# Decoder kernel: layer-1 attention with the queries ahead of a four-lane mix, and one copy of layer-0 attention moved to ScalarE

## The diff under test

In layer-0 attention the copy of the turned probabilities of group 1 from PSUM goes from VectorE to ScalarE, behind the exponentials of group 2. In layer 1 TensorE's body has the queries' transposes of the next entry ahead of the mix, as soon as the first half of the exponentials is done; the mix waits for both halves and, in the cross attention, takes the four lanes in turn. VectorE's last step on an entry (`norm_x`) goes one entry later, behind the next row maximum. The loop over pairs begins one entry later, so that `age` can tell the first two entries from the rest.

```diff
@@ -525,6 +525,7 @@
                     small_exp(b - 1)
                 exps(b, 1)
                 exps(b, 2)
+                pT_out(b, 1)
                 if not last:
                     new_values(b + 1)
                     gate_exp(b + 1)
@@ -705,7 +706,6 @@
                 row_max(b, 2)
                 if not last:
                     qkv_out(b + 1)
-                pT_out(b, 1)
                 if not first:
                     normalise(b - 1)
                 row_max(b, 3)
@@ -1760,13 +1760,14 @@
 
 def over_pairs_ahead(eng, n, far, body):
 
-    body(0, 0, True, far)
-    pairs = (n - 1 - far) // 2
-    with eng.Fori(0, pairs) as i:
-        body(2 * i + 1, 1, False, far)
-        body(2 * i + 2, 0, False, far)
-    for b in range(2 * pairs + 1, n):
-        body(b, b % 2, False, min(far, n - 1 - b))
+    body(0, 0, 0, far)
+    body(1, 1, 1, far)
+    pairs = (n - 2 - far) // 2
+    with eng.Fori(1, pairs + 1) as i:
+        body(2 * i, 0, 2, far)
+        body(2 * i + 1, 1, 2, far)
+    for b in range(2 * pairs + 2, n):
+        body(b, b % 2, 2, min(far, n - 1 - b))
 
 
 def layer1_cross(nc, G):
@@ -1894,7 +1895,7 @@
                 if causal and b:
                     head_gains(b - 1)
 
-            def body(b, par, first, left):
+            def body(b, par, age, left):
                 if left >= 1 and not causal:
                     take_ctx(b + 1)
                 v_out(b)
@@ -1904,7 +1905,7 @@
                     if left >= LEAD:
                         head_gains(b + LEAD)
                 else:
-                    if not first:
+                    if age:
                         rsqrt_var(b - 1)
                     residual(b)
 
@@ -1990,21 +1991,16 @@
 
             def mix(b):
                 pe.wait_ge(s.v_ready, b + 1)
-                pe.wait_ge(s.exped, 2 * (b + 1) - 1)
+                pe.wait_ge(s.exped, 2 * (b + 1))
                 if causal:
                     for n in range(GROUP):
-                        if n == GROUP // 2:
-                            pe.wait_ge(s.exped, 2 * (b + 1))
                         mm = pe.matmul(cols_ps[lane(n), 0, :], v_aug[:, n, :], probs[:, n].rearrange("p c t -> p (c t)"),
                                        start=True, stop=True, skip_group_check=True)
                 else:
-                    for half in range(2):
-                        if half:
-                            pe.wait_ge(s.exped, 2 * (b + 1))
-                        for c in range(GROUPS):
-                            for n in (2 * half, 2 * half + 1):
-                                mm = pe.matmul(cols_ps[lane(n), 0, c * P:(c + 1) * P], v_aug[:, n * GROUPS + c, :], probs[:, n, c, :],
-                                               start=True, stop=True, skip_group_check=True)
+                    for c in range(GROUPS):
+                        for n in range(GROUP):
+                            mm = pe.matmul(cols_ps[lane(n), 0, c * P:(c + 1) * P], v_aug[:, n * GROUPS + c, :], probs[:, n, c, :],
+                                           start=True, stop=True, skip_group_check=True)
                 mm.then_inc(s.mixed, 1)
 
             def turn_back(b):
@@ -2028,31 +2024,34 @@
             queries(0, 0)
             keys(0, 0)
 
-            def body(b, par, first, left):
+            def body(b, par, age, left):
                 if left >= LEAD:
                     pe.wait_ge(s.xT_ready, b + LEAD + 1)
                     pe.wait_ge(s.taken if causal else s.qk_ready, b + LEAD)
                 score(b, par)
-                if not first:
+                if left >= 1:
+                    if age:
+                        pe.wait_ge(s.exped, 2 * b - 1)
+                    queries(b + 1, 1 - par)
+                if age:
                     mix(b - 1)
                 if left >= 1:
-                    queries(b + 1, 1 - par)
                     keys(b + 1, 1 - par)
-                if not first:
+                if age:
                     turn_back(b - 1)
                 turn_shifted(b, par)
                 if left >= LEAD:
                     project(b + LEAD)
                 if left >= LEAD + 1:
                     turn_x(b + LEAD + 1)
-                if not first:
+                if age:
                     turn_o(b - 1)
                     out_project(b - 1)
                 if left >= 1:
                     pe.wait_ge(s.qT_ready, b + 2)
                     pe.wait_ge(s.kT_ready if causal else s.v_new, b + 2)
                 score_turned(b, par)
-                if not first:
+                if age:
                     pe.wait_ge(s.r_ready, b)
 
             over_pairs_ahead(pe, NB, FAR, body)
@@ -2220,11 +2219,13 @@
                     q_bias(b, b % 2)
                 keys_out(0, 0)
 
-            def body(b, par, first, left):
+            def body(b, par, age, left):
                 row_max(b, par)
+                if age == 2:
+                    norm_x(b - 2)
                 if left >= 1 and not causal:
                     keys_out(b + 1, 1 - par)
-                if not first:
+                if age:
                     normalise(b - 1)
                 if left >= 2:
                     if causal:
@@ -2233,14 +2234,13 @@
                         q_bias(b + 2, par)
                 if left >= LEAD and causal:
                     take(b + LEAD)
-                if not first:
+                if age:
                     residual(b - 1)
                 if left >= LEAD and causal:
                     rotate(b + LEAD)
-                if not first:
-                    norm_x(b - 1)
 
             over_pairs_ahead(dve, NB, FAR, body)
+            norm_x(NB - 2)
             normalise(NB - 1)
             residual(NB - 1)
             norm_x(NB - 1)
```

## The computation

```
# L1 cross attention (16 heads of 8, 77 keys)
scores = q @ k.T / sqrt(8) / temperature
x = layernorm(x + softmax(scores) @ v @ Wo + bo)
# L1 causal attention (16 query heads, 4 key and value heads)
q = rope(rms_norm(q) * q_gain);  k = rope(rms_norm(k) * k_gain)
x = x + softmax(where(causal, q @ k.T / sqrt(8), -1e30)) @ v @ wo.T
```

## Where the time went without the edit

| what | us |
|---|---|
| time, median of 3 runs (2511.47 to 2520.09) | 2518.71 |
| the profiled execution, its own time | 2510.82 |
| the profiled execution, its span | 2508.7 |
| TensorE matmul busy | 2101.0 (84%) |
| VectorE busy | 1516.5 (60%) |
| ScalarE busy | 979.0 (39%) |
| of a stretch of 50 us in layer-1 cross attention (1940 to 1990): TensorE, VectorE, ScalarE busy | 46.43, 25.07, 24.42 |
| of a stretch of 100 us in layer-1 causal attention (2200 to 2300): the same | 94.33, 65.02, 49.49 |
| of 620 us in layer-0 attention (40 to 660): the same | 491.01, 514.60, 293.40 |

### Profiler output for the unedited kernel

The page is one execution under the profiler, slowest core; times in us unless marked ns, Lnnn a source line. Parts: engine busy times, 40 slices in busy tenths (PEclk is TensorE's granted clock), DMA queues, the critical chain, the costliest instruction groups (busy, mean ns, idle before and its releaser), DMA issues. The chain is left out here.

```text
span 2508.7 us, 65534 instructions
## 1 busy us (share of the span) xinstructions
PE 2101.0 (84%) x25504; PEld 1518.6 (61%) x25504; DVE 1516.5 (60%) x4151; ACT 979.0 (39%) x2091; POOL 560.6 (22%) x1068
## 2 busy tenths in 40 slices
PE   4877787778799999943875999999989995999967
PEld 2545554555588888842754777777778873454535
DVE  3888888888555555521265666666644553666636
ACT  1444444444344444400112444444344452444422
POOL 1211121112111111123041111111122224555512
PEclk9999999999899999956987999999989996999989
DMA  4000000000000000012360000000000000000000
GB/s 160 0 0 0 0 0 0 0 0 0 1 0 0 0 0 0 0 52 67 95 175 1 0 0 0 0 0 0 1 1 0 0 0 1 0 0 0 1 1 34
DMA packets 32667, 36.97 MB, mean 15 GB/s; under 512 B 9419, under 2 KB 22388, under 8 KB 32360
## 3 DMA queue, kind: packets, MB, share of 16 engines
q1 hardware_dynamic: 30568, 32.28, 3.9%
q0 software_dynamic: 2048, 4.00, 0.6%
HBM read 27.03 MB, written 9.44 MB: 15 GB/s over the span
## 5 line engine op out<-in xcount | busy, mean ns | idle before, releaser
L488 ACT ACTIVATE a_probs<-a_scores,a_nmax 128x128 f32<-128x128 f32 x512 | 146.5, 371 | 226.3 <-DVE a_nmax L585 223.9
L976 DVE RECIPROCAL x_rden<-x_den 128x256 f32<-128x256 f32 x64 | 112.2, 1753 | 81.8 <-ACT x_den L939 81.8
L1715 DVE RECIPROCAL t_rden<-t_den 128x256 f32<-128x256 f32 x64 | 111.9, 1749 | 54.0 <-ACT t_den L1677 54.0
L324 PE MATMUL a_scores<-a_kT,a_qT 128*128 128x512 f32 x256 | 131.8, 596 | 0.0
L1516 POOL TENSOR_TENSOR t_rstd<-t_mv,g_consts 128x1 f32<-128x1 f32 x32 | 33.5, 1048 | 399.8 <-DVE t_mv L1730 399.8
L1885 POOL TENSOR_TENSOR f_gain<-f_gain,g_consts 128x20 f32<-128x20 f32 x32 | 114.1, 3566 | 2.5
L2180 DVE TENSOR_REDUCE f_q_pad<-f_rows_ps 128x16 f32<-128x2048 f32 x32 | 73.4, 2293 | 62.8 <-PE f_rows_ps L1964 62.8
L2086 ACT ACTIVATE f_probs<-f_cols_ps 128x1024 f32<-128x1024 f32 x64 | 62.0, 1021 | 82.1 <-PE f_cols_ps L1982 82.1
L585 DVE TENSOR_REDUCE a_nmax<-a_scores 128x4 f32<-128x512 f32 x128 | 87.6, 684 | 3.1 <-PE a_scores L324 1.5
L2086 ACT ACTIVATE x_probs<-x_cols_ps 77x1024 f32<-77x1024 f32 x64 | 61.8, 1015 | 52.8 <-PE x_cols_ps L1987 52.8
L1670 ACT ACTIVATE t_w_a<-t_score_ps 128x1024 f32<-128x1024 f32 x64 | 65.6, 1025 | 40.6 <-PE t_score_ps L1577 40.2
(11 more groups left out here) (432 smaller groups left out, 5715.0 us busy)
## 6 DMA issues: line engine op xcount, KB each, us to landing
m_w<-in_m_w SPq DMA_DIRECT2D x16, 256.0 KB
expert_slots<-m_zero SPq DMA_DIRECT2D x8, 320.0 KB
m_tok<-expert_slots SPq DMA_DIRECT2D x8, 320.0 KB
expert_results<-m_res SPq DMA_DIRECT2D x8, 320.0 KB, 2.5
g_x<-in_x SPq DMA_DIRECT2D x4, 512.0 KB, 6.2
m_fc_mix<-in_f_fc_mix SPq DMA_DIRECT2D x8, 256.0 KB
m_pj_mix<-in_f_pj_mix SPq DMA_DIRECT2D x8, 256.0 KB
m_pj_s<-in_f_pj_s SPq DMA_DIRECT2D x8, 256.0 KB
```

Source lines behind the costliest of these rows:

```text
L324: pe.matmul(scores[g % 2][:], qT[:, g, :], kT[:, g], start=False, stop=True, skip_group_check=True).then_inc(scored[g], 1)
L488: last = act.activation(probs[:, g, j, :], scores[g % 2][:, j, :], ACT.Exp, bias=nmax[:, g, j:j + 1])
L976: dve.reciprocal(rden[:, PAIR * u:PAIR * (u + 1), :], den[:, PAIR * u:PAIR * (u + 1), :]).then_inc(inverted[u], 1)
L1715: dve.reciprocal(rden[:, PAIR * h:PAIR * (h + 1), :], den[:, PAIR * h:PAIR * (h + 1), :]).then_inc(inverted[h], 1)
```

## Timing with the edit

The edit hardly moved the run time (+0.35%).

The kernel after takes 2525.38 us (median of 22 runs, 2515.97 to 2534.49) beside 2515.84 us of the kernel before (22 runs, 2510.31 to 2525.26): a ratio of 1.0035, interval [1.0025, 1.0046]. That is about 9 us slower.

What follows compares the result with a forecast made beforehand. TensorE was taken to set the cross attention's period of 8.25 us. The terms summed as 2518.71 - 14.2 (cross attention) + 5.5 (causal attention) = 2510.0 us, with layer 0 at 0; range 2500 to 2519 in 8 cases of 10.

Steps and rivals of the forecast that it cites:

- The copy on ScalarE in layer-0 attention changes nothing.: Layer-0 attention: VectorE is freed 0.68 us an entry but only waits longer for TensorE; the ScalarE copy nearly hidden; 0 gain.
- The causal attention loses 0.18 us an entry, 5.5 us.: Layer-1 causal attention: mix goes 0.4 us later behind the queries, delaying oTp and transposes back; 5.5 us more.
- The cross attention gains 0.46 us an entry.: Layer-1 cross attention: mix loads fall from 1.70 to 0.88 us, so keys' loads start at 1955.08, not 1955.54.
- the rival in which they keep their 1.70 us: Cross attention: four-lane mix keeps its old 1.70 us, keys start 0.36 us later, kernel takes 2535 us; no separate chance given.
- Nothing after the keys changes, so 31 x 0.46 = 14 us come off.: Layer-1 cross attention: behind the keys nothing changes, as the maximum comes earlier still; 0.46 us times 31 entries, 14 us less.

## Looking back

### Why the prediction missed

The change was forecast to bring 2510 us (2500 to 2519), a gain of 14 us in the cross attention less 5.5 us lost in the causal one. The kernel took 2525.38 us beside 2515.84, a ratio of 1.0035 [1.0025, 1.0046]. The forecast change was -8.7 us and the measured one +9.5; of the 18 us between them about 10 are the cross attention's (14.2 of gain forecast, about 4.3 left) and about 7 the causal attention's (5.5 of loss forecast, about 12 measured). The prediction held a change within 0.5% likeliest, and the change is that small, but with the other sign: both terms missed the same way.

**The main cause** of the longer time is TensorE's order in the causal attention, the queries' transposes ahead of the mix. With that order put back alone the kernel took 2510.95 us, a ratio of 0.9987 to the kernel before; with it kept and the cross attention's order put back, 2530.41 us, a ratio of 1.0054, against 1.0004 with both orders put back. Both comparisons (1.0035 with 0.9987, 1.0054 with 1.0004) put the causal order at about 12 us of loss. In the traces its entries went from 8.59 to 8.90 us.

1. *The copy on ScalarE in layer-0 attention changes nothing.* Right. The entry stays at 19.33 us, ScalarE fits the copy in ahead of its wait for the gate, and VectorE waits 1.95 rather than 1.35 us for TensorE. With this, the later norm and the later loop kept and both orders put back, the kernel took 2516.69 us, a ratio of 1.0004 [0.9991, 1.0018].

2. *The causal attention loses 0.18 us an entry, 5.5 us.* Right in its mechanism and too small. In the causal attention the mix had four lanes already, and its exponentials were done when the scores ended; so moving it behind the queries hid nothing and delayed ScalarE's copy of its result out of PSUM (oTp), for which TensorE's transposes back wait. The prediction moved oTp by 0.4 us, the loads of the queries; measured are 0.57 us, since TensorE also sat idle 0.17 us between queries and mix. That pushed the transposes of the shifted queries, which go behind the transposes back, later by 0.26 us (0.13 forecast). What follows them added 0.05 us, as forecast, and an entry lost 0.31 us. Over 31 entries that is 9.6 us, and the stage measures 277.0 - 267.2 = 9.8.

3. *The cross attention gains 0.46 us an entry.* Too large in size: 0.29 us was measured in entries at full clock. Four lanes did halve the loads of the mix, from 1.70 to 0.84 us, so the rival in which they keep their 1.70 us fell. The Trainium skill, in "TensorE: Matmul & The Clock Gate", section "Part 3: Packing small matmuls — row/col tiling", states that small matmuls at different tile positions run at the same time in the array; the trace agrees, as the 32 matmuls of the mix took 1.08 us over four lanes and 1.96 over two. The start of the mix, 0.11 us behind the last exponential, and its length were near the forecast (0.1 and 0.88 us). What the sum left out is a hand-over: between the last load of the mix and the keys' first there are 0.20 us, which the old order had between mix and queries. 0.46 - 0.20 + 0.03 is the 0.29 us measured.

4. *Nothing after the keys changes, so 31 x 0.46 = 14 us come off.* This is the step that failed outright. It counted TensorE's wait for the exponentials as free because nothing on the path waited for it, and had no term for the clock. But TensorE's loads now sat idle 0.44 and 0.55 us in every entry, and the granted clock, 1.00 through the old loop in the three profiles that had it, fell to 1.2 GHz in parts of the new one: three entries of one execution took 11.99, 10.53 and 9.19 us instead of 7.96. That execution's stage took 254.4 us beside 254.0 before, so nothing was left of the gain; on average over runs, about 4.3 us are left (a ratio of 0.9987 [0.997, 1.0003] with the new cross order and 1.0004 [0.9991, 1.0018] without, the causal order being the old one in both; the intervals overlap). With the causal order put back and four transposes an entry, whose results nobody uses, put in the wait, the clock stayed at 1.00 in the loop of the profiled run and the kernel took 2506.93 us instead of 2510.95. Averaged over the execution the clock was 0.947 or 0.948 in all 12 of these runs, and 0.939 to 0.946 in the 12 without them. "TensorE: Matmul & The Clock Gate" in the Trainium skill, section "A second HAM failure mode: psum-queue depth-cycling", describes small idle times between groups of matmuls, frequent enough to make the clock go back and forth; the loop here agrees, with 0.44 and 0.55 us of idle loads in an entry and a granted clock of 0.77 over one stretch of 44 us.

So the mean sum is: about 12 us lost in the causal attention, 4 to 5 gained in the cross attention, 1 us or nothing from the rest, against a measured loss of about 9.

What stays open is when the clock falls. The causal attention's loop after, with matmuls in 89.64 of 100 us, stayed at a clock of 1.00. Entries with the same instructions in the same order kept it for 76 us and then lost it in the same execution, and the two profiles of the new cross order without added transposes lost it at different entries. Nor do the profiles show that the old cross order keeps the clock in every run: with both orders put back the average over the execution still ranged from 0.942 to 0.949. Nor was it tested whether the part of the 12 us of the causal order, beyond the 9.4 to 9.8 us by which its stage differs, is real or scatter.

### What to carry to other kernels

A reordering that pays where the next product waits for its input can cost where that input is already there: one function served two attentions, and the order that suited one delayed the other in every entry. Ask for each user of shared code which wait ends last, and what hangs on the piece that moves back. And when a change makes TensorE faster by letting it wait, look at its granted clock as well as at its path: idle time that nobody waits for can still be paid for at half clock, and filling it can be worth more than leaving it.

### What the runs showed that was not expected

- Four transposes of the identity an entry, 0.47 us of loads with no use, made the kernel faster by 4.0 us in the median and its scatter smaller: 2504.6 to 2510.0 us against 2507.11 to 2521.18.
- The cross attention's loop in its new order ran at 2.4 GHz for most of its entries and at 1.2 GHz for some, in both profiles that had it. In the old order (three profiles), and in the new one with its wait filled (one), it was at 2.4 GHz throughout.
- A stretch that the change doesn't touch differs by up to 9 us between profiles: all six agree within 0.9 us at 1070 us, and range from 1360.2 to 1369.3 where the layer-1 Taylor attention starts its reciprocals.
- The half clock shows in weight loads too: four loads of 128 x 128 took 0.87 us at 1.2 GHz and 0.47 us at 2.4 GHz.
